# Gate and up steps taken in pairs, their 64-row fifth passes side by side on the two halves of the array

### What does this kernel compute?

```python
def _expert(x, gw, uw, dw):
    return jax.nn.silu(x @ gw) * (x @ uw) @ dw
shared_out = _expert(x, shared_gate, shared_up, shared_down)
routing_probs = jax.nn.sigmoid(x @ router_w + routing_bias)
scores, indices = jax.lax.top_k(routing_probs, K)      # K = 2 of 3 experts
...
g = jnp.einsum('bsh,ehi->ebsi', x, routed_gate)
u = jnp.einsum('bsh,ehi->ebsi', x, routed_up)
h = jax.nn.silu(g) * u
out_e = jnp.einsum('ebsi,eih->ebsh', h, routed_down)
```

### Which lines change?

Gate and up steps are issued two at a time. For both steps the first four passes of gate and of up are issued as before; then come the four fifth passes, each cut to 64 rows: that of gate reads rows 0 to 63 of weights and tokens, that of up rows 64 to 127. The tokens get a fourth slot whose upper half is a copy of the high part, written by one more ScalarE instruction for each block of 128 tokens. The q and k products, the router and the gates move to later steps, and the logits share the memory of `xn2`.

```diff
-        x2t = sb("x2t", [P, 3, TOK], F32R)
+        x2t = sb("x2t", [P, 4, TOK], F32R)
...
-        logits = sb("logits", [4, T * P])
         xn2_flat = xn[1][:].rearrange("p t c -> p (t c)")
+        logits = xn2_flat[0:4, 0:T * P]
...
-                    7: [("x2", 3)], 8: [("x2", 4)], 9: [("qk", 0), ("qk", 1)], 10: [("qk", 2), ("qk", 3)],
-                    11: [("qk", 4), ("qk", 5)], 13: [("router", 0)], 15: [("logits", 0), ("gates", 0)]}.get(j, [])
+                    7: [("x2", 3)], 8: [("x2", 4)], 9: [("qk", 0), ("qk", 1)], 11: [("qk", 2), ("qk", 3)],
+                    13: [("qk", 4), ("qk", 5)], 15: [("router", 0)], 17: [("logits", 0), ("gates", 0)]}.get(j, [])
...
-                nc.scalar.activation(cols_of(xt[:, 0:2], t), as_cols(src, t, cols_of), ACT.Copy).then_inc(high.handle, 1)
+                ins = nc.scalar.activation(cols_of(xt[:, 0:2], t), as_cols(src, t, cols_of), ACT.Copy)
+                if cols_of is x2_cols:
+                    ins = nc.scalar.activation(xt[P // 2:P, 3, tok_cols(t)], src[P // 2:P, 1], ACT.Copy)
+                ins.then_inc(high.handle, 1)
...
             def gate_up(g, j):
-                hf, ec = j // EC, j % EC
-                if j == 0:
-                    x2_split.wait(pe, g, 2)
-                if j == EC:
-                    x2_split.wait(pe, g)
-                if j >= 3:
-                    hid_done.wait(pe, g, j - 2)
-                for k in range(2):
-                    c = C_GU + 2 * P * ec + P * k
-                    split_mm(ps[:, GU_BANKS[j % 3][k], 0:SHARE[hf].stop - SHARE[hf].start], slice(c, c + P),
-                             lambda x: x2t[:, x, SHARE[hf]], False).then_inc(gu_done.handle, 1)
+
+                for i in (j, j + 1):
+                    hf, ec = i // EC, i % EC
+                    if i == 0:
+                        x2_split.wait(pe, g, 2)
+                    if i == EC:
+                        x2_split.wait(pe, g)
+                    if i >= 3:
+                        hid_done.wait(pe, g, i - 2)
+                    for k in range(2):
+                        c = slice(C_GU + 2 * P * ec + P * k, C_GU + 2 * P * ec + P * (k + 1))
+                        out = ps[:, GU_BANKS[i % 3][k], 0:SHARE[hf].stop - SHARE[hf].start]
+                        passes = ((w_hi, 0, 0), (w_hi, 0, 2), (w_lo, 0, 0), (w_hi, 1, 1))
+                        for n, (wt, wk, xk) in enumerate(passes):
+                            mm(out, wt[:, wk, c], x2t[:, xk, SHARE[hf]], start=(n == 0), stop=False)
+                for i in (j, j + 1):
+                    hf, ec = i // EC, i % EC
+                    for k in range(2):
+                        rows = slice(P // 2 * k, P // 2 * (k + 1))
+                        c = slice(C_GU + 2 * P * ec + P * k, C_GU + 2 * P * ec + P * (k + 1))
+                        mm(ps[:, GU_BANKS[i % 3][k], 0:SHARE[hf].stop - SHARE[hf].start], w_lo[rows, 1, c],
+                           x2t[rows, 1 + 2 * k, SHARE[hf]], start=False, stop=True).then_inc(gu_done.handle, 1)
...
-                    gate_up(g, j)
+                    if j % 2 == 0:
+                        gate_up(g, j)
```

More of the change, by code:

```diff
@@ L780, in _ @@
             v.memset(v_img[:], 0.0)
-            v.memset(logits[:, TOK:T * P], 0.0)
             v.memset(tok[96:P, NB], 0.0)
```

### Where does the old version spend its time?

How to read it: one execution, slowest core, us unless ns; L and a number is a source line. 1 busy time by engine, 2 the same in 40 slices (tenths; PEclk the granted TensorE clock), 3 DMA queues, 4 the chain that set the end, 5 groups by cost and what they waited for, 6 DMA issues and landing times.

```text
span 802.6 us, 17161 instructions
## 1 busy us (share of the span) xinstructions
PE 749.5 (93%) x6580; PEld 658.5 (82%) x6580; DVE 498.8 (62%) x1499; ACT 312.5 (39%) x713; POOL 122.8 (15%) x174
## 2 busy tenths in 40 slices
PE   3449999999999999999999999999999999999998
PEld 1337799869998799878998699987998789977987
DVE  6654855677375763868456773858647783657433
ACT  2603652164423563154522554134621545235320
POOL 2230220310211120311203111302203102101000
PEclk8657999999999999999999999999999999999999
DMA  7930022100400013000311005000220004000000
GB/s 229 251 98 19 2 87 62 37 25 5 148 16 25 25 54 95 23 20 25 105 44 40 22 5 148 20 20 25 73 76 25 2 25 130 19 5 25 1 1 23
DMA packets 36652, 41.76 MB, mean 52 GB/s; under 512 B 9207, under 2 KB 33687, under 8 KB 36381
## 3 DMA queue, kind: packets, MB, share of 16 engines
q1 hardware_dynamic: 35035, 37.52, 16.2%
q0 software_dynamic: 1536, 3.15, 1.4%
HBM read 12.79 MB, written 4.27 MB: 21 GB/s over the span
## 4 chain that ended last, share of the span: by engine, by line
PE 81%; DVE 10%; issue 2%; SPq 2%; POOL 2%; DMA 1%; ACT 1%; ACTq 0%; DVEq 0%; POOLq 0%
PE ps L912 43%; PE ps L1088 19%; PE ps L965 4%; PE ps L1002 3%; PE ps L973 2%; PE ps L1016 2%; PE ps L918 2%; SPq L297 2%; PE ps L924 1%; PE ps L1023 1%; DVE stats L615 1%; PE ps L956 1%; DVE h L697 1%; DVE ctx_n L691 1%; PE ps L1033 1%
## 5 line engine op out<-in xcount | busy, mean ns | idle before, releaser
L912 PE MATMUL ps<-x2t,w_hi 128*128 128x256 f32 (+3 forms) x1200 | 291.0, 310 | 0.0
L912 PE MATMUL ps<-x2t,w_lo 128*128 128x256 f32 (+3 forms) x800 | 232.1, 303 | 0.0
L912 PEld LDWEIGHTS ps<-x2t,w_hi 128*128 128x128 f32 (+1 forms) x1200 | 201.5, 184 | 4.3 <-issue 0.5
L1088 PE MATMUL ps<-w_down,hid 128*128 128x192 f32 (+1 forms) x960 | 186.8, 336 | 10.8 <-DVE h L764 5.8
L748 DVE TENSOR_TENSOR hid<-sg,ps 128x256 f32<-128x256 f32 (+1 forms) x192 | 90.9, 473 | 138.2 <-PE ps L912 116.7
L1088 PEld LDWEIGHTS ps<-w_down,hid 128*128 128x128 f32 (+1 forms) x960 | 153.6, 187 | 19.4 <-issue 7.3
L912 PEld LDWEIGHTS ps<-x2t,w_lo 128*128 128x128 f32 (+1 forms) x800 | 147.0, 184 | 2.4 <-issue 0.2
L505 ACT ACTIVATE sg<-ps 128x256 f32<-128x256 f32 (+1 forms) x192 | 81.5, 425 | 135.9 <-PE ps L912 133.9
L664 DVE TENSOR_REDUCE mx<-ps 128x4 f32<-128x612 f32 x96 | 73.9, 785 | 9.1 <-PE ps L965 8.8
L764 DVE SCALAR_TENSOR_TENSOR h<-ps,rt,h 128x192 f32<-128x192 f32 (+1 forms) x120 | 49.9, 416 | 47.5 <-PE ps L1088 46.1
L474 ACT ACTIVATE hid<-ps 128x459 f32<-128x459 f32 x96 | 53.2, 554 | 47.4 <-PE ps L1002 37.7
(11 more groups left out here) (116 smaller groups left out, 966.8 us busy)
## 6 DMA issues: line engine op xcount, KB each, us to landing
q_stack<-qk_parts SPq DMA_DIRECT2D x48, 160.0 KB, 3.0
k_stack<-qk_parts SPq DMA_DIRECT2D x48, 160.0 KB, 3.0
q_stack<-qk_parts SPq DMA_DIRECT2D x48, 80.0 KB, 2.2
k_stack<-qk_parts SPq DMA_DIRECT2D x48, 80.0 KB, 2.0
hid<-in_w_split SPq DMA_DIRECT2D x8, 458.0 KB, 8.7
out<-h SPq DMA_DIRECT2D x8, 384.0 KB
patches<-in_patches SPq DMA_DIRECT2D x8, 300.0 KB, 2.9
w_down<-in_w_down SPq DMA_DIRECT2D x1, 1152.0 KB, 15.3
```

Of the source, the lines that this page charges most:

```text
L912: ins = mm(out, l, r, start=(i == 0), stop=(i == 4))
L1088: ins = mm(ps[0:n_tok(t), bank, 0:D], hid[:, CH * e + c, tok_cols(t)], w_down[:, CH * e + c], start=(c == 0), stop=(c == CH - 1))
```

### What were the times without the change?

| what | value |
|---|---|
| time, median of 3 runs | 801.07 us (801.03 to 801.2) |
| profiled execution: its own time / its span | 804.71 / 802.6 us |
| PE busy / PEld busy | 749.5 us (93%) / 658.5 us (82%) |
| DVE busy / ACT busy | 498.8 us (62%) / 312.5 us (39%) |
| mean granted TensorE clock | 0.968 of full speed |
| chain that ended last: PE, of it the passes at L912 | 81%, 43% |
| multiply of gate by up (L748, DVE) | x192, mean 473 ns |

### Faster or slower?

Run time went up by 3.8%.

The changed kernel takes 831.69 us (median of 4, 830.26 to 832.37) where the one before, timed beside it, takes 801.05 us: a ratio of 1.0376, 95% interval 1.0356 to 1.0397, or about 30 us slower. The prediction said 811 us and 794 to 823 us: the direction holds, the size does not.

A forecast was written before the change was run, and what follows sets the result against it. TensorE was taken to bound the gate and up steps. From 801 us, 27 saved in slots, 21 for round trips, 13 for loads and 3 for a silu gave 811 us, with 794 to 823 us in 8 of 10 cases.

The forecast's parts named there:

- fixed distance of 0.12 and 0.16 us: Gate and up steps on TensorE: passes start 0.12 us apart for 256 tokens and 0.16 us for 356.
- two halves share a slot: Fifth passes of a pair of steps: four become two slots if halves run side by side, 27 us saved.
- no gap stands between the steps: Gate and up steps: passes follow without gap and carry the chain of waits, so their loss or gain moves the end.
- 0.22 us plus 0.14 us of loads: Each of 96 changes to half-height passes and back: 0.22 us round trip (21 us), about 0.14 us unhidden loads (13 us).
- the four-row turns of the logits: Like case in the earlier trace: five logits turns, 1.08 us, of which 0.86 explained, leaving 0.22 us as round trip.
- 21 + 13 - 27 = +7 us: Gate and up passes: 21 us round trips and 13 us unhidden loads added, 27 us of slots saved.
- The added ScalarE copies and later events are off the path: Fourth-slot copies on ScalarE and the later events: claimed to be off the path, with no time in the sum.
- one silu at the end of a group: Group's end: both silus and products follow the last pass; one silu more, 0.43 us, precedes next scores: 3 us.
- strongest way to a faster kernel: Halves' loads slip under the full pass's drain: 798 us, or 788 with half the round trip; chance of faster 0.23.

### Why was the prediction right in direction and 20 us short?

The main cause of the 30 us is the paired order of the steps, not the half-height passes. With the order alone (full fifth passes, no copies) the kernel took 820.3 us, 19 us over the 801 before; with the copies into the fourth slot as well, 825.5; with the half-height passes as well, that is the whole change, 831.7. So order 19, copies 5, halves 6. The traces agree: from one group's first gate pass to the next's, a steady group took 92.74 us before, 2.41 more with the order alone, 0.83 more with the copies and 0.68 more with the halves; seven times that is 17, 6 and 5 us. "Order" takes in the later steps of q, k, router and logits and the logits' new place, which were not undone by themselves; the kernel with halves in single steps had the logits' new place too, and no wait for them stands in its list.

- **That the passes of a step start at a fixed distance of 0.12 and 0.16 us, and that two halves share a slot: right. That no gap stands between the steps: true before, and no longer after.** After the change TensorE's share of the chain that ended last fell from 81 to 71%, and VectorE's rose from 10 to 15% and ScalarE's from 1 to 4%. The trace after has the two halves of a pair start at most 5 ns apart, mostly 3 or 4. The Trainium skill, "TensorE: Matmul & The Clock Gate", Part 3, The mechanism and Measured speedup vs the span model, has matmuls in different row groups start about 4 ns apart; the trace agrees.
- **That going to half height and back would cost 0.22 us plus 0.14 us of loads, 0.36 in all, taken from the four-row turns of the logits: right in sum, with parts that were off the opposite way.** The trace after gives 0.39 us where full passes of 356 tokens follow, 0.36 and 0.35 on average over all round trips of 256 and 356 tokens, and a kernel with halves in every single step 0.40. Weight loads wait 0.23 us each way. The Trainium skill, "TensorEngine Tiling (Array Packing)", Key Properties, says that changing the tiling mode drains the engine; the trace agrees by those 0.23 us. The up half does not start one load later, as the 0.14 us had it: both halves' loads go side by side, 4 ns apart, and the first pair takes 0.10 us over its slot. The change-over itself takes 0.29 us where 0.22 was put: 0.09 going in, 0.09 going out, and 0.11 more for the first full pass. That the two errors nearly cancel is luck.
- **That the array's part, round trips and loads less the slots saved, would come to 21 + 13 - 27 = +7 us: right in size.** With the half passes alone undone the kernel got 6 us faster. A kernel with twice the round trips, the copies and none of the paired order took 843.9 us, 43 over before; of these, its 192 round trips less the slots saved make 38 us by the starts.
- **"The added ScalarE copies and later events are off the path": the step that failed.** The sum gave the whole reordering 3 us, for one silu at the end of a group, and the copies nothing. The order alone cost 19. Half of that is one place: the turn of the last x2 block and the q and k products that wait for its split had a step's ten passes between them and now stand side by side, so TensorE waits 1.1 us in each of 7 groups, 1.35 with the copies. Moving q, k, router and logits two steps later took 9.5 us from the order alone and 10.6 from the changed kernel. The turns of x1, put two by two behind a pair of steps, wait 6.5 us with the order alone where they waited 1.4. The end of the group, by the starts from its last gate or up pass to the next group's first, went from 49.91 to 50.18 us with the order alone, 7 x 0.27 = 1.9 us, near the 3 predicted. About 3 us of the order's 19 are not assigned; its four runs spread over 4.8.
- **The copies, the other half of that step.** Each is 268 ns of ScalarE between a turn and its split. ScalarE is busy 38% of the time, but turn, copy, split and consumer are one chain, and they cost about 5 us. Of the 0.83 us that they add to a group, the wait before q and k, 1.1 us without them and 1.35 with them, has a third; a turn of x1 that waits for VectorE and the end of the group have a third each.

The prediction's strongest way to a faster kernel was that the halves' loads slip under the drain of the full pass; they did not, as weight loads stood idle 0.23 us at each change-over. The range ended at 823 us, 12 over the sum; the order and the copies cost 24 where the sum had 3. The direction had a right reason, since the array's part alone costs 6 us, but four fifths of the loss came from elsewhere.

### What carries over to other kernels?

When a change makes two units of work one, list what used to stand between them: each producer and consumer that the second unit kept apart now meets, and its whole latency (turn, copy, split) becomes a wait, even on engines that are busy a third of the time. Price a change of the array's height per round trip from any like case in the trace, and it must save more in slots than that: here two slots of 0.12 to 0.16 us a round trip against about 0.36.

### What did the runs show of the hardware that was not expected?

A round trip from full passes to 64-row passes and back cost, beyond its slots, the same with one pair of halves inside as with two (0.40 and 0.39 us at 356 tokens, where full passes follow), so the price here is per change-over and not per half pass. The first pair after a change-over lasts 0.43 us and a full pass 0.33, 0.10 us more for two loads of 64 rows that start 4 ns apart. The Trainium skill, "TensorE: Matmul & The Clock Gate", LDWEIGHTS (loading the stationary operand), puts a load at its columns divided by 1.2, whatever its rows; for 128 columns that is an estimate of 107 ns. The 0.10 us here agrees, and so do the rows: the load's record lasts 0.18 us with 64 rows and 0.19 with 128, longer than the estimate.
